# FFN loop of a cross-attention and mixture kernel: diagonal operands laid out by DMA, one exponential per pair, mask sums, mix values and low halves on GpSimd

**Profile.** The page is one execution under the profiler, slowest core; times in us unless marked ns, Lnnn a source line. Parts: engine busy times, 40 slices in busy tenths (PEclk is TensorE's granted clock), DMA queues, the critical chain, the costliest instruction groups (busy, mean ns, idle before and its releaser), DMA issues.

```text
span 466.7 us, 25753 instructions
## 1 busy us (share of the span) xinstructions
PE 411.9 (88%) x10859; PEld 357.9 (77%) x10859; DVE 395.6 (85%) x744; ACT 343.4 (74%) x941; POOL 133.5 (29%) x142
## 2 busy tenths in 40 slices
PE   1877989999999986578989999999999999999985
PEld 1666778888988975457878888788788878787874
DVE  5887788898998963668989999999999999999962
ACT  6576778888878744366877887788779878877872
POOL 7545779889888832000000000000000000000000
PEclk9999999999999998688999999999999999999999
DMA  7963866446541000000000000000000000000000
GB/s 169 365 212 102 247 201 219 167 150 216 173 153 49 1 4 1 1 1 3 4 8 0 5 5 5 0 5 5 0 5 5 5 0 5 5 2 3 8 8 13
DMA packets 18157, 29.51 MB, mean 63 GB/s; under 512 B 3016, under 2 KB 14024, under 8 KB 18120
## 3 DMA queue, kind: packets, MB, share of 16 engines
q1 hardware_dynamic: 18120, 28.97, 19.4%
HBM read 28.05 MB, written 0.92 MB: 62 GB/s over the span
## 4 chain that ended last, share of the span: by engine, by line
DVE 41%; PE 30%; issue 12%; ACT 12%; DMA 1%; SPq 1%; DVEq 1%; POOL 0%; ACTq 0%; POOLq 0%
DVE ctxf_all L964 8%; DVE ctxf_all L940 6%; PE ps L1065 5%; ACT pf L511 4%; DVE ah L992 4%; DVE attnf L975 4%; PE ps L1299 2%; PE ps L1098 2%; PE ps L1112 2%; PE ps L1114 2%; PE ps L1113 2%; PE ps L1080 2%; ACT p L514 2%; ACT ctxT L505 2%; DVE eq L894 1%
## 5 line engine op out<-in xcount | busy, mean ns | idle before, releaser
L617 ACT ACTIVATE e_sb<-ps,smn 128x56 f32<-128x56 f32 x256 | 76.2, 374 | 0.4 <-DVE smn L982 0.4
L617 ACT ACTIVATION_READ_ACCUMULATOR e_sb<-ps,smn 128x1 f32 x256 | 67.3, 275 | 0.0
L964 DVE TENSOR_TENSOR ctxf_all<-mixp,diag_h 128x3584 f16<-128x3584 f16 x32 | 63.2, 2017 | 0.0
L391 POOL TENSOR_TENSOR nat<-ctxf_all,nat 128x640 f16<-128x640 f32 x32 | 54.9, 1717 | 24.9 <-ACT nat L500 24.9
L1065 PE MATMUL ps<-ident,nat 128*128 128x128 f16 x768 | 57.1, 223 | 5.3 <-DVE ctxT L747 2.6
L397 POOL TENSOR_TENSOR p<-pf,p 128x672 f16<-128x672 f32 x32 | 55.2, 1726 | 18.5 <-ACT p L514 18.5
L1065 PEld LDWEIGHTS ps<-ident,nat 128*128 128x128 f16 x768 | 45.4, 100 | 8.2 <-issue 6.4
L500 ACT CAST nat<-ctxf_all 128x1536 f16<-128x1536 f32 x32 | 47.5, 1483 | 5.3 <-DMA ctxf_all<-in_ctx_dram 3.1
L747 DVE COPY ctxT<-ps 128x1024 f16<-128x1024 f16 x64 | 42.4, 681 | 2.4 <-PE ps L1065 2.3
L511 ACT ACTIVATE pf<-ps 128x672 f32<-128x672 f32 x32 | 23.7, 741 | 25.4 <-PE ps L1098 25.4
L1234 PE MATMUL ps<-xn,mT 128*128 128x112 f16 x256 | 41.8, 221 | 0.0
(11 more groups left out here) (173 smaller groups left out, 1228.4 us busy)
## 6 DMA issues: line engine op xcount, KB each, us to landing
ctxf_all<-in_ctx_dram SPq DMA_DIRECT2D x32, 704.0 KB
ctxf_all<-in_ctx_dram SPq DMA_DIRECT2D x32, 46.0 KB
x_all<-in_x_dram SPq DMA_DIRECT2D x4, 224.0 KB
out_dram<-y_all SPq DMA_DIRECT2D x32, 28.0 KB
ctxf_all<-in_ctx_dram SPq DMA_DIRECT2D x32, 18.0 KB
fwq_nat<-in_L_ffn_Wq_dram SPq DMA_DIRECT2D x1, 512.0 KB, 6.0
fwk_nat<-in_L_ffn_Wk_dram SPq DMA_DIRECT2D x1, 512.0 KB, 6.2
fwv_nat<-in_L_ffn_Wv_dram SPq DMA_DIRECT2D x1, 256.0 KB, 6.0
```

What stands on the lines that cost most here:

```text
L391: pool.tensor_tensor(nat[k][:, 1, 7 * C:], ctxf[k][:, 7 * C:], nat[k][:, 0, 7 * C:], ALU.subtract).then_inc(natlo2, 1)
L617: last = act.activation(e_sb[:, k, b, 0:S], ps[:, b, S * k:S * k + S], ACT.Exp, bias=smn[:, K16 * b + k:K16 * b + k + 1], scale=-1.0, accu ...
L964: last = dve.tensor_tensor(dv[:, part, :, :, :], mixp[:, part, :, :].unsqueeze(2).broadcast_to((P, 2 * NQ, HALF, H)), diag_h[:, :, :].unsq ...
```

**Timings so far.**

- time, median of 3 runs: 469.38 us (469.25 to 469.58)
- span of the profiled execution: 466.7 us
- TensorE busy, share of the span: 411.9 us, 88%
- VectorE: 395.6 us, 85%
- ScalarE: 343.4 us, 74%
- GpSimd: 133.5 us, 29%, all of it ahead of the FFN loop
- DMA queue of the kernel: 18120 packets, 28.97 MB, 19.4% of 16 engines
- FFN loop, about 204 to 444 us of the span: VectorE busy 224.6, ScalarE 189.8, GpSimd 0 of 240 us
- chain that ended last, by engine: VectorE 41%, TensorE 30%, issue 12%, ScalarE 12%, DMA 1%

**Task.**

```python
# x is (32, 56, 128), ctx_1024 is (32, 1500, 128); H, DH, E, K = 16, 64, 8, 2
def ffn(x, Wq, Wk, Wv, Ws, Wd, Wo):
    q = jnp.einsum('btc,hdc->bhtd', x, Wq)
    k = jnp.einsum('btc,hdc->bhtd', x, Wk)
    gate_v = jnp.einsum('btc,hec->bthe', x, Ws)
    w, sel = jax.lax.top_k(gate_v, K)
    wsig = jax.nn.sigmoid(w)
    oh = jax.nn.one_hot(sel, E, dtype=x.dtype)
    mix_v = jnp.einsum('bthk,bthke->bthe', wsig, oh)
    proj_v = jnp.einsum('btc,edc->bted', x, Wv)
    v = jnp.einsum('bthe,bted->bhtd', mix_v, proj_v)
    scores = jnp.einsum('bhid,bhjd->bhij', q * scale, k)
    probs = jax.nn.softmax(scores, axis=-1)
    attn = jnp.einsum('bhij,bhjd->bihd', probs, v)
    gate_o = jnp.einsum('btc,hec->bthe', x, Wd)
    _, sel_o = jax.lax.top_k(gate_o, K)
    mask_o = jax.nn.one_hot(sel_o, E, dtype=x.dtype).sum(axis=3)
    res = jnp.einsum('bthe,bthd,efd->bthf', mask_o, attn, Wo)
    return res.sum(axis=2)
x = x + xattn(layernorm(x), ctx_1024, ctx_1024, ...)
x = x + ffn(layernorm(x), ...)
```

**Change tried.**

- `dv`, `dm` and `pj` are no longer made in SBUF. Three DRAM tensors, one row for each partition, are zeroed once by five DMAs while the context streams. For each pair, the small values are written into their diagonal places by DMA (4 mask transfers of 112 blocks of 64 B, one mix transfer of 896 blocks of 64 B, one projection transfer of 896 blocks of 256 B), and then each whole tensor is read back into SBUF: 7,616 B a partition for `dv`, 7,168 B for `dm`, 2,048 B for `pj`, 2.15 MB a pair together.
- All these DMAs are issued by the sync engine in one order for each pair: masks written, mixes written, `dv` read, projections written, `pj` read, the result of pair i - 2 stored, `dm` read. It waits for a write to land before the read behind it. Masks of a pair are written only when the `dm` read of the pair before has landed.
- Gates and projection are one matmul each over 112 token rows, where 16 matmuls each had placed them by quarters; the 16 mix transposes fall away. The values product is 96 matmuls of 56 columns where it was 48 of 224.
- The exponentials are one instruction on a tile `sh` = scores minus their minimum, which VectorE makes from PSUM; VectorE also sums the rows.
- GpSimd makes the sums of the two picks, the mix values with their low halves, and the low halves of the attention.

```diff
@@ storage @@
+        NT, TG = 2 * S, 14
+        MB, OB = 2 * H, HG * E
+        GV = TG * MB + MB
+        VROW, OROW, JROW = 8 * GV - MB, NQ * HALF * OB, 8 * 2 * DH
+        dv_dram = nc.dram_tensor("dv_dram", (P, VROW), F16).ap()
+        dm_dram = nc.dram_tensor("dm_dram", (P, OROW), F16).ap()
+        pj_dram = nc.dram_tensor("pj_dram", (P, JROW), F16).ap()
...
-        n_dv, n_dm, n_pj = NQ * 2 * HALF * H, NQ * HG * HALF * E // 2, NQ * 2 * DH
-        assert n_dv + n_dm + n_pj <= RING * TK * C
-        dv = ctxf_all[:, 0:n_dv].bitcast(F16).rearrange("p (s k t h) -> p s k t h", s=2, k=NQ * 2, h=H)
-        dm = ctxf_all[:, n_dv:n_dv + n_dm].bitcast(F16).rearrange("p (k r t j) -> p k r t j", k=NQ * HG, r=2, j=E // 2)
-        pj = ctxf_all[:, n_dv + n_dm:n_dv + n_dm + n_pj].bitcast(F16).rearrange("p (s k d) -> p s k d", s=2, d=DH)
+        chosen = sb("chosen", [P, H, E], F16)
+        chosen_o = sb("chosen_o", [P, 4, HG, E], F16)
+        thp = sb("thp", [P, H, E])
+        mix = sb("mix", [P, H, E])
+        mixs = sb("mixs", [P, E, 2, 2, H // 2], F16)
+
+        assert VROW + OROW + JROW + E * 2 * DH <= 2 * RING * TK * C
+        dv_row = ctxf_all[:, 0:VROW // 2].bitcast(F16)
+        dm_row = ctxf_all[:, VROW // 2:(VROW + OROW) // 2].bitcast(F16)
+        pj_row = ctxf_all[:, (VROW + OROW) // 2:(VROW + OROW + JROW) // 2].bitcast(F16)
+        pjn = ctxf_all[:, (VROW + OROW + JROW) // 2:(VROW + OROW + JROW) // 2 + E * DH].bitcast(F16).rearrange(
+            "p (e s d) -> p e s d", s=2, d=DH)
+        dm = dm_row.rearrange("p (q t n e) -> p q t n e", q=NQ, t=HALF, n=HG)
+        pj = pj_row.rearrange("p (g s d) -> p g s d", s=2, d=DH)
+
+        def dv(g, b, part, par):
+
+            of_g = dv_row[:, GV * g:GV * g + TG * MB].rearrange("p (t s a k) -> p t s a k", s=2, a=2, k=H // 2)
+            return of_g[:, S // 8 * b:S // 8 * (b + 1), part, par, :]
+
+        def mix_blocks():
+
+            return bass.AP(tensor=dv_dram.tensor, offset=0, ap=[[GV, NT], [16 * VROW, E], [1, MB]])
+
+        def mask_blocks(q):
+            return bass.AP(tensor=dm_dram.tensor, offset=q * HALF * OB, ap=[[OROW + OB, HALF], [32 * OROW, 4], [1, OB]])
+
+        def projected_blocks():
+            return bass.AP(tensor=pj_dram.tensor, offset=0, ap=[[2 * DH, NT], [16 * JROW, E], [1, 2 * DH]])
+
         smn = sb("smn", [P, 2 * K16])
         e_sb = sb("e_sb", [P, K16, 2, SLOT])
+        sh = sb("sh", [P, 2, K16, S])
...
@@ sync engine @@
+            sp.wait_ge(c_zero, 18)
+            zeros = e_sb[:, :, :, :].rearrange("p k b j -> p (k b j)").bitcast(F16)
+            for rows, n in ((dv_dram, VROW), (dm_dram, OROW), (pj_dram, JROW)):
+                for at in range(0, n, 2 * K16 * 2 * SLOT):
+                    wide = min(n - at, 2 * K16 * 2 * SLOT)
+                    sp.dma_start(rows[:, at:at + wide], zeros[:, 0:wide]).then_inc(d_zero, 16)
...
+            sp.wait_ge(d_zero, 16 * 5)
+
+            def masks_and_mixes(i):
+
+                after(sp, f_mo, i + 1)
+                after(sp, d_dm, 16 * i)
+                for q in range(NQ):
+                    sp.dma_start(mask_blocks(q), chosen_o[HALF * q:HALF * q + HALF, :, :, :].rearrange("t h n e -> t h (n e)")).then_inc(d_dmw, 16)
+                after(sp, f_mix, i + 1)
+                after(sp, d_dv, 16 * i)
+                sp.dma_start(mix_blocks(), mixs[0:NT, :, :, :, :].rearrange("t e s a k -> t e (s a k)")).then_inc(d_mixw, 16)
+                sp.wait_ge(d_mixw, 16 * i + 16)
+                after(sp, f_vt, i)
+                sp.dma_start(dv_row, dv_dram[:, :]).then_inc(d_dv, 16)
+
+            def masks_back(i):
+
+                sp.wait_ge(d_dmw, 64 * i + 64)
+                after(sp, f_a, i)
+                sp.dma_start(dm_row, dm_dram[:, :]).then_inc(d_dm, 16)
+
+            def projections(i):
+
+                after(sp, f_pje, i + 1)
+                after(sp, f_pjl, i + 1)
+                after(sp, d_pj, 16 * i)
+                sp.dma_start(projected_blocks(), pjn[0:NT, :, :, :].rearrange("t e s d -> t e (s d)")).then_inc(d_pjw, 16)
+                sp.wait_ge(d_pjw, 16 * i + 16)
+                after(sp, f_vt, i)
+                sp.dma_start(pj_row, pj_dram[:, :]).then_inc(d_pj, 16)
+
+            def result_out(i):
+
                 after(sp, f_y, i + 1)
                 for b in range(2):
                     sp.dma_start(out.rearrange("n t c -> (n t) c")[bass.ds(i * (2 * S) + b * S, S), :],
                                  y_all[SLOT * b:SLOT * b + S, bass.ds(i * C, C)]).then_inc(d_out, 16)
+
+            for i in range(NP):
+                masks_and_mixes(i)
+                projections(i)
+                if i >= 2:
+                    result_out(i - 2)
+                masks_back(i)
+            result_out(NP - 2)
+            result_out(NP - 1)
...
@@ gpsimd @@
+            def picks(i):
+
+                pool.wait_ge(t_[9], i + 1)
+                after(pool, d_dmw, 64 * i)
+                pool.tensor_tensor(chosen_o[0:NT, :, :, :].rearrange("p h n e -> p n h e"),
+                                  oh1[0:NT, H:, :].rearrange("p (n h) e -> p n h e", n=HG),
+                                  oh2[0:NT, H:, :].rearrange("p (n h) e -> p n h e", n=HG), ALU.add).then_inc(f_mo, 1)
+                pool.tensor_tensor(chosen[0:NT, :, :], oh1[0:NT, 0:H, :], oh2[0:NT, 0:H, :], ALU.add).then_inc(f_mv, 1)
+
+            def mixing(i):
+
+                after(pool, f_th, i + 1)
+                pool.tensor_scalar(thp[0:NT, :, :], th[0:NT, :, :], 1.0, 0.5 * MIX_UP, ALU.add, ALU.mult).then_inc(f_thp, 1)
+                pool.wait_ge(f_thp, i + 1)
+                pool.wait_ge(f_mv, i + 1)
+                pool.tensor_tensor(mix[0:NT, :, :], thp[0:NT, :, :], chosen[0:NT, :, :], ALU.mult).then_inc(f_mxx, 1)
+                by_parity = lambda t: t[0:NT, :, :].rearrange("p (k a) e -> p a k e", a=2)
+                after(pool, d_mixw, 16 * i)
+                for a in range(2):
+                    pool.tensor_tensor(mixs[0:NT, :, 0, a, :].rearrange("p e k -> p k e"), by_parity(thp)[:, a, :, :],
+                                      by_parity(chosen)[:, a, :, :], ALU.mult).then_inc(f_mxx, 1)
+                pool.wait_ge(f_mxx, 3 * i + 3)
+                for a in range(2):
+                    last = pool.tensor_tensor(mixs[0:NT, :, 1, a, :].rearrange("p e k -> p k e"), by_parity(mix)[:, a, :, :],
+                                             mixs[0:NT, :, 0, a, :].rearrange("p e k -> p k e"), ALU.subtract)
+                last.then_inc(f_mix, 1)
+
+            def low_attention(i):
+
+                after(pool, f_a, i - 1)
+                for b in range(2):
+                    k = slice(K16 * b, K16 * b + K16)
+                    pool.wait_ge(f_nrm, 2 * i - 1 + b)
+                    pool.wait_ge(f_ahi, 2 * i - 1 + b)
+                    pool.tensor_tensor(ah[:, k, 1, :], attnf[:, k, :], ah[:, k, 0, :], ALU.subtract).then_inc(f_alo, 1)
+
+            picks(0)
+            for i in range(NP):
+                mixing(i)
+                if i > 0:
+                    low_attention(i)
+                if i < NP - 1:
+                    picks(i + 1)
+            low_attention(NP)
...
@@ scalar @@
                 after(act, f_g, i + 1)
                 after(act, f_top, i)
-                act.copy(g_sb[:, :, :].rearrange("p (g q n) e -> p q g (n e)", g=2, q=NQ),
-                         ps[:, 2, 0:2 * P].rearrange("p (q g m) -> p q g m", q=NQ, g=2)).then_inc(f_ge, 1)
+                act.copy(g_sb[0:NT, :, :].rearrange("p k e -> p (k e)"), ps[0:NT, 2, 0:2 * P]).then_inc(f_ge, 1)
 
             def half_turns(i):
                 act.wait_ge(f_ge, i + 1)
                 after(act, f_mix, i)
-                act.activation(th[:, :, :], g_sb[:, 0:16, :], ACT.Tanh, scale=0.5).then_inc(f_th, 1)
-
-            def exps(i, b):
-
-                if b == 0:
-                    after(act, f_mx, i + 1)
-                    after(act, f_et, i)
-                    after(act, f_ri, i)
-                for k in range(K16):
-                    last = act.activation(e_sb[:, k, b, 0:S], ps[:, b, S * k:S * k + S], ACT.Exp,
-                                          bias=smn[:, K16 * b + k:K16 * b + k + 1], scale=-1.0,
-                                          accum_out=rs[:, 2 * k + b:2 * k + b + 1])
-                last.then_inc(f_e, 1)
...
@@ scalar, iteration @@
                     after(act, f_pj, i + 1)
-                    after(act, f_vt, i)
-                    after(act, f_pjl, i)
-                    act.copy(pj[:, 0, :, :], ps[:, 3, :].rearrange("p (q d) -> p q d", d=DH)).then_inc(f_pje, 1)
-                if front:
-
-                    after(act, f_tr, i + 1)
-                    after(act, f_d, i)
-                    act.copy(mixp[:, 0, :, :], ps[:, 2, 0:P].rearrange("p (q h) -> p q h", h=H)).then_inc(f_tre, 1)
...
                     gates_out(i + 1)
-                if front:
-                    exps(i, 0)
                 if nxt:
```

(181 more changed lines are left out.)

21 lines of the change are left out of this document (5 added, 16 removed).

**After the run.** Run time went up by 6.7%.

The changed kernel takes 498.86 us (median of 5 runs, 497.06 to 503.28) where the kernel before takes 469.25 us: a recorded ratio of 1.0668, 95% interval 1.0616 to 1.0720 (the two medians alone give 1.063). It is slower by 29.6 us. The profiled executions are further apart, 501.4 us of span against 466.7 us, as the profiled one was the longest of the changed kernel's five.

What follows compares the result with a forecast made beforehand. The prediction took the DMA chain around the sync engine to bound the FFN loop, at 17.3 us an iteration: 469 us before, plus 18 for the iterations, plus 6 for filling the loop, makes 493 us, range 462 to 530.

Steps and rivals of the forecast that it cites:

- its own terms: VectorE in the FFN loop: about 8.3 us a pair removed, a subtraction and a row sum of about 1.1 us each added.
- TensorE's pace: TensorE in the FFN loop: nearly full already, loses perhaps 1 us, so its iteration is near 15.5 us.
- GpSimd's low halves: Two low halves moved from VectorE to GpSimd: about 1.3 us each instead of 0.69, with TensorE's expert sums waiting.
- the chain around the sync engine: Each pair's DMA writes and reads in the FFN loop decide: 16 to 17 us an iteration if small blocks are cheap, else 19 or more.
- 6.7 us of reads at 320 GB/s: Reading each pair's 2.15 MB back from DRAM, at the rate the queue showed in the kernel before.
- at least 3.4 us of small blocks: Writing some 2,240 small blocks a pair to DRAM, priced by the time of a small packet.
- three landings of 1.8 us: Three transfers of each pair stand in series, each landing 1.8 us after issue at best.
- The 24 ns a packet: Price of a small DMA packet, used for each pair's block writes; a 64 B block might cost twice that.
- The term of the sum that was too small: The FFN iteration: taken as 17.3 us against 16.2 before, adding 18 us over the loop.
- filling the loop: Extra time while the FFN loop fills: about 6 us, added once to the total.
- later picks: The next pair's picks come later, behind VectorE's row sum, with GpSimd's mix values between them and the write; no separate size.
- The strongest way to the other side: Large reads well over 320 GB/s, chain hidden under TensorE: 15.2 us an iteration, 457 us; chance of faster 0.21.

**Why the prediction was right.**

The main cause: each pair's operands now make round trips through DRAM that one engine issues and waits for in series, and the 224 KB write of the projected values, issued 0.45 us behind the 952 KB read of `dv`, lands only after 5.5 us. The round that sets the pace runs from one write of the mix values over these landings, TensorE, VectorE and GpSimd to the mix write of two pairs later. In one piece of the trace it took 36.4 us, 11.0 of them for the transfers, and no engine is full over the loop. So iterations of 15 and of 20 us and more take turns, and the mean rose from 16.19 to 17.93 us. Issuing the projection write ahead of the 952 KB read, with the same transfers and bytes, gave 464.0 us and an iteration of 15.62 us; leaving out all pairs' transfers but the first gave 458.3 us and 15.29 us.

- That VectorE would be freed but TensorE would not be far below. Forecast: VectorE to about 10 us an iteration (its own terms, 15.2 - 8.3 + 2.2, give 9.1), TensorE's pace near 15.5 us. Measured: VectorE 130.2 us busy in 240 us, 9.7 us an iteration; without the transfers an iteration takes 15.29 us. Right, and it is why the change had less than 1 us an iteration to win.
- That GpSimd's low halves would cost about 1.3 us each and hold the expert sums. Each took 1.16 us, and TensorE waited 5.6 us for them in 15 iterations, 0.4 us each. Right in kind, and small.
- That the chain around the sync engine decides, at 16 to 17 us an iteration, taken as 17.3. It does, and the mean is 17.93 us. The total came nearer than its parts, which is in part luck. The forecast added 6.7 us of reads at 320 GB/s, at least 3.4 us of small blocks and three landings of 1.8 us. Measured, the three landings that the sync engine waits for, with their own bytes in them, are 2.1 us (mix write), 5.5 us (projection write) and 4.7 us (mask read), and it waited 175.8 us for them over the kernel, 11.0 us a pair. The bytes were not what bound: with all of them in place the loop ran at 15.62 us. The 24 ns a packet came from the FFN loop of the kernel before, with 1960 packets of 0.80 MB in all, 408 B each on average, so it was no price of a 64 B block; a mix write of 896 blocks of 64 B landed in 2.1 us, where a 64 KB weight load at the start of the kernel landed in 1.8 us. The landing furthest from 1.8 us was that of the projection write, which moves 224 KB but queued behind the large read. In a stretch from one mix write to the next with no wait for another engine, the sync engine took 16.6 us.
- The term of the sum that was too small is the iteration: 1.1 us more than before was forecast, 18 us over the loop, and the profiles show 1.74 us, 26.2 us over 15 iterations. The sum left out what TensorE does after a long wait: in one long iteration it stood still for 3.7 us, the granted clock was then 0.50, 1.2 GHz, and values, projection and the transposes of the exponentials took 6.26 us, where with the write issued first they took 3.63 us at the full clock. Over the loop the three were busy 33.8 + 21.3 + 16.7 us against 26.6 + 17.0 + 15.6 us, 0.84 us an iteration. That the clock follows from the waits is shown by the kernels with the write first and without the transfers, both at 0.99 over the loop; its cost was not measured apart from them. An estimate from these numbers: 36.4 us for two iterations, less 3.2 us for the earlier landing of the projections and 2.6 us for the clock, makes 30.6, or 15.3 an iteration, near the 15.62 us that were measured. By it the shorter wait carries a little more than half of what the swap gained, and the clock the rest.
- That filling the loop would cost about 6 us. The profiles show 3.7 us more ahead of the first score reduction and 4.8 us more behind the last, 8.5 us together. Of the former the zeroing of the DRAM tensors explains about 2 us, measured by adding it alone to the kernel before (470.7 us, ratio 1.0050, and a first reduction 2.0 us later); the prediction had not named it.
- That later picks would lengthen the chain. They do: with the row sum moved behind them the kernel took 493.8 us where the changed kernel took 498.9, and its trace shows 0.8 us less an iteration in the twelve iterations from the third reduction on. The ratios, 1.0607 against 1.0668, have overlapping intervals, so the size is not settled.
- The strongest way to the other side was an iteration of 15.2 us with the chain hidden, by reads at well over 320 GB/s. That is nearly what the kernel does with the write issued first, 15.62 us and 464.0 us, but by another way: the forecast did not see that the order of two transfers decides between the two outcomes.

Not taken apart is the wait for the landing of the mask read, 67.3 us in all, behind which the next pair's masks and mixes are written.

The page "DMA: Bandwidth & Descriptors" of the Trainium skill says, under "Two DMAs through the same engine are not ordered", that descriptors of one queue start in order on an engine. The trace agrees: a write issued 0.45 us after a 952 KB read landed after 5.5 us, and issued ahead of it after 3.0 us. The same section has a DMA that reads what another wrote wait for that one's semaphore. So the kernel waits for each write to land before the read behind it, and the trace has these waits: 28.3 us for the mix writes and 80.2 us for the projection writes.

The page "TensorE: Matmul & The Clock Gate" of the Trainium skill, under "What's actually happening", says that the array's clock is 1.2 or 2.4 GHz by how busy it has been. By that rule a wait for data is paid twice, as time stood still and as slower work behind it; the windows with a granted clock of 0.50 behind a wait of 3.7 us agree.

**What to carry to other kernels.**

When an engine's work is replaced by a round trip through DRAM, list the landings that are waited for one after another and what stands ahead of each in its queue; average DMA load says little, for here the engines were busy 50% of the loop in the slow kernel and 53% in the fast one. Issue a small transfer whose landing something waits for ahead of a large one that is ready at the same time. And look first at the next limit: here TensorE stood less than 1 us below VectorE, so bringing VectorE's work from 15.2 to 9.7 us an iteration won only 9 us in the whole kernel even with the transfers left out. Where iterations of two lengths take turns, read the chain over two of them: the mean hides that every second one waits.

**What the runs showed that I had not expected.**

- One swap of two transfers was worth more than the whole loss: the ratio went from 1.0668 to 0.9928.
- A write of 896 blocks of 64 B to DRAM landed in 2.1 us.
- The values product in 96 matmuls of 56 columns took 1.70 us at the full clock, and 2.76 us at the lower level.
